# Three sets of scan rows out of PSUM: the scaled ones head by head on ScalarE, the unscaled one on VectorE

### What does this kernel compute?

```python
k = k / jnp.maximum(jnp.linalg.norm(k, axis=-1, keepdims=True), 1e-12)
alpha = jax.nn.sigmoid(alpha_raw) * 0.5
beta = jax.nn.sigmoid(beta_raw) * 2.0

def t_step(M, kv):
    k_t, v_t = kv
    Mk = jnp.einsum('bhde,bhe->bhd', M, k_t)
    forget = Mk[..., :, None] * k_t[..., None, :]
    write = v_t[..., :, None] * k_t[..., None, :]
    return (M - alpha * forget + beta * write, None)
...
x = x + _L0_attn_ref(xn, ...) * _silu(_L0_ffn_ref(xn, ...))
```

### What does the change do?

ScalarE writes `vb` and `kac`, each as two instructions of one head (one PSUM bank), with the rate as the instruction's scale; VectorE copies `kc`, also head by head. The values' rows are taken ahead of the first turn's activation, the keys' behind it. Semaphores keep the two engines off the same keys' bank at the same time: ScalarE starts with head 1 and takes head 0 when VectorE has copied it, and VectorE takes head 1 when ScalarE has. The scan and TensorE's next transposes wait for all six pieces.

```diff
--- before.py
+++ after.py
@@ -221,7 +221,7 @@
     with stage(nc, "x_loaded", "wa_loaded", "wb_loaded", "w1_even", "w1_odd", "w2_loaded0", "w2_loaded1", "w2_loaded2", "raw_loaded",
                "tables_loaded", "var_ready", "rstd_ready", "half_ready", "ksum_ready", "knorm_ready", "spread_v", "dve_chain", "xn_ready",
                "in_psum", "taken", "late_in_psum", "late_taken", "x_high", "x_low", "kn_ready", "logit_ready", "exp_ready", "cw_ready",
-               "sigmoid_ready", "rate_ready", "scan_in_psum", "scan_ready", "vtok_ready", "w1_high", "w1_low", "w_high", "w_low",
+               "sigmoid_ready", "rate_ready", "scan_in_psum", "scan_ready", "rows_scaled", "vtok_ready", "w1_high", "w1_low", "w_high", "w_low",
                "scan_even", "scan_odd", "hidden_done", "act_ready", "y_done", "y_scaled", "y_added", "gate_ready", "tables_ready", "kbd_ready", "select_loaded",
                "steps_done", "steps_in_psum", "steps_ready"
                ) as (block, z):
@@ -364,7 +364,6 @@
             e.tensor_tensor(m["cw"][:, :, 0:E], pr, r1.broadcast_to(shape), ALU.mult).then_inc(z["cw_ready"], 1)
 
             e.wait_ge(z["scan_in_psum"], 2)
-            e.wait_ge(z["rate_ready"], 1)
 
             def rows(name):
                 return m[name][:].rearrange("p (t h d) -> p h d t", t=C0, h=HPG)
@@ -372,13 +371,12 @@
             def banks(at):
                 return m["bank"][:, at:at + HPG, :].rearrange("p h (d t) -> p h d t", d=DH0)
 
-            def rate(name):
-                return m[name][:].unsqueeze(2).unsqueeze(3).broadcast_to((P, HPG, DH0, C0))
-
-            e.tensor_tensor(rows("vb"), banks(6), rate("beta"), ALU.mult)
-            e.tensor_tensor(rows("kac"), banks(4), rate("alpha"), ALU.mult)
-            e.tensor_copy(rows("kc"), banks(4)).then_inc(z["scan_ready"], 1)
-            e.wait_ge(z["scan_ready"], 1)
+            for h in range(HPG):
+                if h:
+                    e.wait_ge(z["rows_scaled"], HPG + 1)
+                e.tensor_copy(rows("kc")[:, h], banks(4)[:, h]).then_inc(z["scan_ready"], 1)
+            e.wait_ge(z["scan_ready"], HPG)
+            e.wait_ge(z["rows_scaled"], 2 * HPG)
 
             ends, count = (z["scan_even"], z["scan_odd"]), [0] * HPG
             shape = (P, SUB, R0, DH0)
@@ -442,6 +440,17 @@
                 e.wait_ge(z["late_in_psum"], late[what, i] + 1)
                 e.activation(dst, bank(what, i)[rows, :], ACT.Copy).then_inc(z["late_taken"], 1)
 
+            def scaled_scan_rows(dst, rate, at, parts):
+
+                e.wait_ge(z["scan_in_psum"], parts)
+                for at_h in range(HPG):
+                    h = at_h if dst == "vb" else HPG - 1 - at_h
+                    if dst == "kac" and h == 0:
+                        e.wait_ge(z["scan_ready"], 1)
+                    e.activation(m[dst][:].rearrange("p (t h d) -> p h d t", t=C0, h=HPG)[:, h],
+                                 m["bank"][:, at + h, :].rearrange("p (d t) -> p d t", d=DH0), ACT.Copy, scale=m[rate][:, h:h + 1]
+                                 ).then_inc(z["rows_scaled"], 1)
+
             def w1_high(c):
                 e.wait_ge(z[w1_loaded[c % 2]], 16 * (c // 2 + 1))
                 e.activation(m["w1H"][:, w_chunks[c], :], m["w1_raw"][:, c % 2], ACT.Copy).then_inc(z["w1_high"], 1)
@@ -488,9 +497,12 @@
             e.wait_ge(z["w1_high"], 1)
             w1_high(1)
             e.wait_ge(z["wb_loaded"], 16 * len(SMALL))
+            e.wait_ge(z["rate_ready"], 1)
+            scaled_scan_rows("vb", "beta", 6, 1)
             for i in range(len(turns)):
                 activate(i)
                 if i == 0:
+                    scaled_scan_rows("kac", "alpha", 4, 2)
                     for s in seqs:
                         take_late(m["k4T"][:, s], "kT", s)
                 if i == 1:
```

### What does the profiler show before the change?

One profiled execution on the slowest core, in us unless ns is written; L12 is line 12 of the kernel. 1 busy time (PEld: TensorE's weight loads), 2 busy tenths in 40 slices (PEclk: granted clock), 3 DMA queues, 4 the chain that ended last, 5 costly groups with the idle time before them and its releaser, 6 DMA issues. The chain is left out here.

```text
span 609.1 us, 12897 instructions; the slowest of 8 cores (594.7 to 609.1 us)
## 1 busy us (share of the span) xinstructions
PE 551.3 (91%) x5024; PEld 447.1 (73%) x5024; DVE 470.8 (77%) x873; ACT 352.4 (58%) x838; POOL 238.0 (39%) x162
## 2 busy tenths in 40 slices
PE   8859999999997997689999989888979999989795
PEld 7749999999976666466666767677756777666694
DVE  3999999999816887998888885553888888866334
ACT  4526765656543363647777666644467877757423
POOL 3404365244316542555544450214655554511111
PEclk9767888888888896989999999999999999989898
DMA  7485100000002000100000001100100000000001
GB/s 194 116 262 192 37 2 19 2 2 1 1 1 80 10 3 0 27 19 11 13 15 19 20 19 34 46 1 2 27 19 19 19 19 20 19 2 1 1 1 35
DMA packets 13390, 20.20 MB, mean 33 GB/s; under 512 B 3081, under 2 KB 8594, under 8 KB 13330
## 3 DMA queue, kind: packets, MB, share of 16 engines
q1 hardware_dynamic: 13330, 19.38, 11.6%
HBM read 13.81 MB, written 0.52 MB: 24 GB/s over the span
## 5 line engine op out<-in xcount | busy, mean ns | idle before, releaser
L1411 ACT ACTIVATE early<-bank,nmax 128x512 f32<-128x512 f32 (+3 forms) x128 | 66.2, 525 | 80.8 <-PE bank L1040 43.9
L601 PE MATMUL bank<-w,turned 128*128 128x128 f32 x576 | 84.3, 311 | 0.0
L601 PEld LDWEIGHTS bank<-w,turned 128*128 128x128 f32 x576 | 81.1, 226 | 1.1 <-ACT turned L455 1.0
L455 ACT ACTIVATE turned<-bank,b 128x256 f32<-128x256 f32 x144 | 56.5, 476 | 29.1 <-PE bank L588 29.0
L741 POOL TENSOR_TENSOR work<-work,sint 128x512 f32<-128x512 f32 x28 | 37.2, 1346 | 89.1 <-ACT work L726 86.8
L1555 DVE TENSOR_REDUCE nmax<-bank 128x2 f32<-128x1024 f32 (+1 forms) x64 | 51.2, 821 | 23.8 <-PE bank L1217 23.6
L115 POOL TENSOR_TENSOR nrm<-nrm,minus_half 128x16 f32<-128x16 f32 x16 | 58.8, 3674 | 4.8 <-DVE nrm L750 3.5
L547 POOL TENSOR_TENSOR acc<-acc,ys 128x256 f32<-128x256 f32 x32 | 29.2, 912 | 69.6 <-ACT ys L465 69.5
L588 PE MATMUL bank<-xH,w1H 128*128 128x256 f32 x144 | 47.1, 327 | 1.2 <-POOL w1L L107 1.2
L1511 POOL TENSOR_TENSOR early<-v,rsum 128x512 f32<-128x512 f32 x16 | 27.2, 1700 | 52.2 <-DVE rsum L1562 52.2
L588 PE MATMUL bank<-xL,w1H 128*128 128x256 f32 x144 | 43.6, 303 | 0.0
(11 more groups left out here) (270 smaller groups left out, 1514.7 us busy)
## 6 DMA issues: line engine op xcount, KB each, us to landing
v2s<-v SPq DMA_DIRECT2D x30, 130.0 KB, 2.3
w_raw<-in_w SPq DMA_DIRECT2D x3, 768.0 KB, 8.6
w<-in_w SPq DMA_DIRECT2D x3, 768.0 KB, 9.9
early<-early SPq DMA_DIRECT2D x8, 128.0 KB, 2.8
wqkv_raw<-in_wqkv SPq DMA_DIRECT2D x1, 768.0 KB, 4.2
turned<-in_wqkv SPq DMA_DIRECT2D x1, 768.0 KB, 5.8
x<-in_x SPq DMA_DIRECT2D x2, 256.0 KB, 3.7
woT<-in_woT SPq DMA_DIRECT2D x1, 512.0 KB, 9.4
```

The source lines that it names most:

```text
L455: e.activation(m["hact"][:, i % 2, f, :], m["bank"][:, 2 * (i % 2) + f // 2, (f % 2) * GC:(f % 2 + 1) * GC], ACT.Silu, bias=m["b1"][:, x * ...
L601: ins = e.matmul(m["bank"][:, 4 + i % 2, n * P:(n + 1) * P], m["hact"][:, i % 2, f, n * P:(n + 1) * P], m["w2"][:, x, f, :], start=(f == 0 ...
L1411: ins = e.activation(m["p1"][:, h, KOFF[k]:KOFF[k] + KLEN[k]], m["bank"][:, FS + h, AT[k]:AT[k] + KLEN[k]], ACT.Exp, bias=m["nmax"][:, p % ...
```

### How long did it take before?

| | |
|---|---|
| time, median of 3 runs (lowest, highest) | 604.33 us (601.85, 605.1) |
| profiled execution: span of the slowest core, core 3 | 609.1 us |
| same execution: span of core 1, of core 5 | 600.8, 601.4 us |
| mean granted clock of cores 1 and 3 | 0.953, 0.917 |
| busy share on core 3: PE, DVE, ACT, POOL | 91%, 77%, 58%, 39% |
| time between two turns of experts, in mid stage, core 1 and core 3 | 3.22, 3.73 us |
| granted clock on core 1, from 30 to 40, 40 to 45 and 45 to 50 us | 0.81, 0.70, 1.00 |
| ScalarE's wait for the raw weights of a later stage, core 1, up to 65.51 us | 4.89 us |

### What happened to the run time?

Run time went down by 0.53%.

| | before | changed |
|---|---|---|
| median, us (lowest, highest of 8 runs each) | 604.38 (601.85, 612.61) | 600.79 (598.74, 646.68) |
| ratio to the kernel before, 95% interval | | 0.9947 (0.9927 to 0.9968) |
| profiled execution, span of the slowest core | 609.1 (core 3) | 598.4 (core 5) |
| span of core 5 | 601.4 | 598.4 |

A forecast was written before the change was run, and what follows sets the result against it. VectorE was taken to bound the kernel around the change, alone emptying three sets of rows from PSUM. Starting 3.3 us earlier, less 0.1 us for leaks, gave 604.3 - 3.2 = 601.1 us, between 598.4 and 604.2.

The forecast's parts named there:

- two chains: End of the stage: the experts' chain and the chain of 320 scan operations hang on the same point; both move by 3.3 us.
- first step: Head of the stage: scan and TensorE's transposes start near 34.6 us instead of 37.89, 3.3 us earlier.
- VectorE's copies: Two copies of 128x512 left on VectorE, about 0.93 us each, from 32.56 to about 34.4 us.
- ScalarE's eviction: 128x512 out of PSUM on ScalarE: 0.60 us plain, estimated 0.9 us with spread-out writes; the last ends near 34.5 us.
- ScalarE's idle stretch: ScalarE idle for 11.85 us before the scan: both values' evictions and the first keys' one were to fit into it.
- From there to the end of the kernel: Behind the earlier start: the 3.3 us carry over, later stages keep their length, 0.1 us taken off for leaks.
- The wait of ScalarE for the raw weights of a later stage: ScalarE on core 1 waits 4.89 us for weights; their transfer follows the experts' pace, so the wait moves along.
- The way to slower: TensorE's shorter pause keeps its clock low for longer: fifteen more slow experts cost 7.7 us, giving 608.8 us; slower: chance 0.07.
- head term: Start of scan and transposes at the head of the stage: 3.3 us earlier than before.

### Why was the prediction right?

**The main cause.** The rows that the scan needs were three instructions in line on VectorE, 5.3 us in all behind the routing arithmetic, while ScalarE stood idle for 11.85 us. With two of the three on ScalarE the scan starts 3.05 us and TensorE's transposes 3.03 us sooner behind the last routing instruction; the stage ends 3.2 us sooner, and the kernel is 0.53% faster (ratio 0.9947, interval 0.9927 to 0.9968; 600.79 us against 604.38). With both starts put back and everything else left as changed it took 604.22 us, ratio 0.9998: the earlier start is the whole of the gain.

**What bounds the stage.** The prediction said that two chains, the experts on TensorE and the 320 operations of the scan on VectorE, hang on the same point, and that both move. That held, and both count, but not alike. With the scan alone put back by 2.9 us the kernel took 603.62 us (ratio 1.0002), all of the gain gone though the experts kept their early start; the stage ended 3.8 us later in the trace, since TensorE also ran at a lower clock behind its long waits. With the transposes alone put back by the same 2.95 us, on cores at the full clock, the stage ended 1.3 us later in the trace, less than half of the gain. Put back by 6.1 us, twice what the change had moved them, they cost 3.7 us at the full clock and 6.2 us on cores at a granted clock of 0.81. That was on a second chip, with most cores at 0.81, and the ratio was 1.0014 (interval 0.9977 to 1.0051) where the changed kernel had 0.9950 (0.9912 to 0.9987) beside it. At the stage's end the changed kernel shows the same balance: on four of eight cores TensorE waits 2.3 to 4.9 us for the scan's result, on the other four it is the last itself. A core at a granted clock of 0.81 hangs on the experts alone: there the stage ended 12.6 us later in the kernel before (156.2 against 143.6 us from the last routing instruction), and the scan's result waits for TensorE; with the change, on the second chip, it ended at 153.8 us, 2.4 us earlier.

**The size of the first step.** Both chains were to start 3.3 us earlier, and they did by 3.05: this term was too large. VectorE's copies were sized right enough (1.00 us for the first 128x512, 0.93 predicted). ScalarE's eviction took 1.11 to 1.15 us, where 0.9 was predicted from the plain one of 0.60 and VectorE's surcharge for spread-out writes. Two things were missed: an operand of one value per partition goes with 0.11 us more on ScalarE (0.705 us with a bias of that kind against 0.597 us plain, at 128x512 in the same profile), and the writes 64 bytes apart with another 0.42 us, against 0.32 us for VectorE (half of 1.86 less 1.23). One of the four evictions is on the path, so this cost 0.2 us. The other three are not: they end 2 us before VectorE's copy releases the last. Of the three that the prediction had put into ScalarE's idle stretch, only the first keys' row lies there, though. The values' two come ahead of the first turn's activation and delay it by some 3 us (25.63 us before, 28.73 after). That cost nothing, since TensorE reads its result only behind the transposes, from 36.31 us on.

The Trainium skill (ScalarE: Activation LUTs, What ACT_TABLE_LOAD costs) adds about 93 ns for each operand that is a pointer to one value per partition; this trace agrees, with 0.108 us. The Trainium skill (SBUF — State Buffer, Door 1: The DMA port swizzle) says that going to a new 16-byte line with every access has a price. The extra time of both engines would fit that, as every element of the rows goes to a line of its own, but no run here writes at another distance, so it is not shown.

**From there to the end of the kernel.** Predicted: the start carries over whole, less 0.1 us. Measured: 3.2 us at the end of the stage for 3.05 at its head, equal within the scatter of about 1 us between cores. The wait of ScalarE for the raw weights of a later stage was to move along with the experts, and it did: it ends 28.6 us behind the start of the last routing instruction against 31.8 before (means of the cores at the full clock), and lasts 1.4 to 5.0 us against 3.2 to 4.9. The later stages take 419.0 to 424.8 us in both kernels.

**The way to slower that did not come.** A shorter pause could have left TensorE's granted clock low for longer. Over seven microseconds from the start of the transposes it was 0.52 to 0.69 before, and 0.59 to 0.84 in the changed kernel; mid stage it was 0.98 to 1.00 in both, but for the two cores that stood at 0.81 in the execution before.

**How sure.** That the sum (3.2) and the measured gain (3.6 us in the medians, 3.2 by the ratio) agree so closely is partly luck: the interval of the ratio allows 1.9 to 4.4 us, and the head term was 0.25 us too large. So is the side of the half per cent that it fell on. The traces are the firmer ground, as 3.05 us at the head repeats on every core within 0.01 us. The prediction reckoned with no effect of one chain on the other, and the traces show one: VectorE's operations take longer beside GpSimd's additions for the experts (1.31 us against 0.75 for two of them). It did not change the sum.

### What carries over to other kernels?

Where an engine with the critical chain empties PSUM for it and another is idle, moving an eviction is worth what the row takes from start to start (here 1.71 us of VectorE's 1.86), even where the other engine is a tenth slower at it (1.12 us against 1.00 for 128x512), as long as at most one of its pieces lies behind the critical engine's. Before counting on the gain, look at every chain that starts from the same point: here two end within 2 to 5 us of each other at the full clock. The later start of the scan alone took the whole gain away, and that of the experts alone 1.3 of 3.2 us, so the two are not worth the same and neither can be left out. Compare traces from an event ahead of the change, on the cores at the same clock; the spans of the two profiled executions differ by 10.7 us here and only 3.2 belong to the change.

### What did the runs show of the hardware?

- A late result can cost TensorE twice. With the scan held back by 2.9 us, cores on which TensorE waited 4.85 to 7.71 us did the 56 matmuls behind the wait in 3.9 us (on core 1 at a granted clock of 0.50), the two that waited 2.24 and 2.25 us in 2.1 us (on core 3 at 1.00), and the stage's end moved by 3.8 us on the mean. The changed kernel has one core of the first kind: 4.86 us of wait, 3.72 us of matmuls at 0.54. A short wait is no safeguard: after 2.26 to 2.29 us the same 56 took 2.12 to 2.76 us in the changed kernel, up to 3.35 us in the kernel before, and 3.73 us at 0.54 on core 4 with the transposes held back by 3 us. The Trainium skill (TensorE: Matmul & The Clock Gate, What's actually happening) has activity release the clock and idleness bring the half rate back, which agrees with the low clock behind these waits.
- The two chains do not slide freely against each other. On the fourteen cores at the full clock of the kernel before and the changed one, the scan's result comes either 1.8 us before the end of TensorE's fillers, or 2.1 to 2.2 or 4.7 us after it, and with the scan held back also 7.6 us after; no core lies between. The traces show where the chains touch: VectorE's operations run longer beside GpSimd's, and GpSimd adds up one expert's output in each turn. With the values' rows alone on ScalarE, core 4 (two of VectorE's operations take 0.75 us together where GpSimd is idle, and here 1.31):

```profile
148.16 0.29 DVE L403 TENSOR_TENSOR mu<-vb,mu 128x16 f32<-128x16 f32 x2
148.32 0.74 POOL L557 TENSOR_TENSOR acc<-acc,ys 128x256 f32<-128x256 f32 x1 [2.37 <-ACT ys L473]
148.37 1.31 DVE L405 TENSOR_TENSOR s<-mu,kc 128x256 f32<-128x256 f32 x2
149.60 0.75 DVE L408 TENSOR_TENSOR turned<-turned,s 128x256 f32<-128x256 f32 x2
```

On core 4 of the changed kernel a step of the scan for both heads takes 2.88 us from start to start while GpSimd is idle, 3.42 us with such an addition in it, and from 100 to 113 us 3.20 to 3.24 us, the time of one turn of experts: the scan runs in step with the experts there. That this is what leaves only those few distances at the end was not tested by a run.

- In the profile before, cores 2 and 3 were granted 0.81 and 0.82 from 90 to 177 us, cores 0 and 1 of the same die 0.98 and 1.00; an expert takes 3.73 us at the lower one and 3.22 at the higher. The Trainium skill (TensorE: Matmul & The Clock Gate, Seeing it yourself) has a peak-current limit that takes the whole die to 13/16 of the clock, which is 0.81; the size agrees, but here it held for two cores of the four, and the measurement decides.
